# A decoder kernel on 8 cores: the front block's instructions and loads in another order

## The chip, the cores and the metric

One Trainium2 chip, all 8 cores, one sequence of the batch on each core. There is no traffic between the cores. The metric is the device time in microseconds of the slowest core.

## The reference

Per core: x (256 tokens by 256 channels) goes through three residual blocks. `_layernorm` here has no weights.

```python
x = x + memory_read(_layernorm(x))        # gelu(xn @ W_K.T @ W1.T) @ W2.T, hidden width 64
x = x + cross_attention(_layernorm(x), ctx)   # one head of 256, with biases
x = x + decoder(_layernorm(x))            # 6 layers, 16 heads of 64, window 64, rotary, gated FFN

def _L0_xattn_ref(q_in, k_v, Wq, bq, Wk, bk, Wv, bv):
    q = q_in @ Wq + bq; k = k_v @ Wk + bk; v = k_v @ Wv + bv
    sim = jnp.einsum('bid,bjd->bij', q, k) * 256 ** (-0.5)
    return jnp.einsum('bij,bjd->bid', jax.nn.softmax(sim, axis=-1), v)
```

The six layers each have a QKV product (256 to 3072), local attention, an output product and a gated feed-forward part of inner width 682.

## The kernel before, in words

There are two blocks of code, one after the other; a block ends when every engine has come to its end, so nothing of the second starts until the slowest engine has left the first. `front` (L308 on) does the memory read and the cross attention, the layer normalization that feeds the decoder, and a part of the weight preparation of layer 0. `layers` does the six layers, in an order written out by hand in lists (PE_START, ACT_START and so on). Both handle the 256 tokens as two tiles of 128.

**Weight splitting.** The QKV product takes each weight as a high and a low part. The six QKV chunks of a layer are loaded raw (`W.load`, L282, 512 KB each), and each chunk is split in two pieces of 128x512. ScalarE makes the high part (`W.split_high`, L300); GpSimd subtracts it from the raw weight (`W.split_low`, L305). Pieces 0 to 8 (FRONT_PIECES = 9) are split in the front. Pieces 9, 10, 11 are split in the first step of the layers, by the ("split", 0, p) items of ACT_START and POOL_START. Pieces 0 and 1 need raw chunk 0, pieces 2 and 3 raw chunk 1, and so on; piece 8 needs raw chunk 4.

**The front, engine by engine.** Each engine runs its own list in order.

- TensorE: `fold` (L416, W1 by W_K), `turn(0)` (L403, transposes of the normalized x), `keys(0)` (L409), the hidden product (L428), `keys(1)`, the read (L435), the product Wq by keys (L441, `wqk_ready`), `score_bias(0)` (L447), `turn(1)`, `score_bias(1)`, the scores (L459), v (L465), the transposes of the probabilities (L471), and the cross products (L477).
- ScalarE: copies of what was transposed (L484), `bias_high` (L495, 12x1620), gelu (L497), `kT` (L501), splits 0 to 3, the copy `wqk` (L506), the copies after `turn(1)`, splits 4 to 6, the two exponentials (L513), the copies `probsT` (L517), splits 7 and 8.
- VectorE: statistics and `apply` of the first normalization (L545, L552, L558), `bq_wide`, three instructions that make the rows of biases (L571, L572, L575; the last waits for `bias_high`), the residual of the read (L579), statistics and `apply(1)`, the maximum and its negative (L588, L590), `v` (L593), the residual of the cross attention (L599), statistics and `apply(2)`, which makes `res`, the input of the layers.
- GpSimd: fills, then `root(s)` (L531 and L533, the reciprocal square roots of normalization s) and the low splits: root(0), piece 0, root(1), pieces 1 to 8, root(2).
- Loads: ScalarE's queue issues wk_mem, w1t_mem, ctxT, wk. SyncE's queue issues x, the identity, w2t, bqk, the three loads of biases, raw chunk 0, wqt, wv, bv, raw chunks 1 to 3, the constants, the scales, and the rest of layer 0's weights.

In the code a wait such as `pe.wait_ge(ctx_in, 32)` holds all that stands behind it on that engine.

Of the kernel before, what the change touches and what calls it, by code (L numbers as in the profile page):

```python
# [6 lines left out]
ALU = mybir.AluOpType  # L7
# [4 lines left out]
P = 128  # L12
CORES, TOKENS, DIM = 8, 256, 256
TILES = TOKENS // P
# [45 lines left out]
FRONT_PIECES = 9  # L60
# [24 lines left out]
    ("input", 0), ("split", 0, 9), ("split", 0, 10), ("unit", 0, 0, Q), ("unit", 0, 0, K), ("unit", 0, 1, Q), ("turn", 0, 0, Q),  # L85
# [222 lines left out]
def front(nc, T, D, W):  # L308

    with ExitStack() as ctx:  # L310
# [61 lines left out]
        def _(sp):  # L372
# [25 lines left out]
        def _(pe):  # L398
# [23 lines left out]
            pe.wait_ge(ctx_in, 32)  # L422
            keys(0)
# [6 lines left out]
            keys(1)  # L430
# [3 lines left out]
            for t in range(TILES):  # L434
                pe.matmul(read_b[t][:, 0, :], hidT[:, t * P:(t + 1) * P], w2t_mem[:], start=True, stop=True).then_inc(read_ready, 1)  # L435

# [12 lines left out]
            pe.wait_ge(bq_spread, 1)  # L449
# [12 lines left out]
            pe.wait_ge(wv_in, 16)  # L462
            for t in range(TILES):
                for h in range(HALVES):
                    last = pe.matmul(v_b[:, t, :], ctxT[:, h, t * P:(t + 1) * P], wv[:, h, :], start=(h == 0), stop=(h == HALVES - 1))  # L465
            last.then_inc(v_ready, 1)
# [14 lines left out]
        def _(act):  # L481
# [12 lines left out]
            act.wait_ge(bias_in, 48)  # L494
            act.copy(bias_high[:], bias_raw[:]).then_inc(bias_high_made, 1)  # L495
# [7 lines left out]
            for piece in range(4):  # L503
                W.split_high(act, piece)
# [4 lines left out]
            for piece in range(4, 7):  # L509
                W.split_high(act, piece)  # L510
# [32 lines left out]
        def _(dve):  # L543
# [24 lines left out]

            dve.wait_ge(bias_in, 48)
# [7 lines left out]
            for t in range(TILES):  # L577
                dve.wait_ge(read_ready, t + 1)
# [694 lines left out]
```

## Time and profile before

| | |
|---|---|
| median of 2 timed runs | 438.08 us (429.66 and 446.5) |
| profiled execution, its time | 427.24 us |
| its span, slowest core | 425.4 us |
| spans of the 8 cores | 422.9 to 425.4 us |
| instructions | 8666 |

The profiled execution has a span of 425.4 us on its slowest core and 1.84 us around it. All times in the rows below are microseconds from the start of the span, and all come from this one execution. TensorE is busy for 93% of the span.

### The profile page before, as it was taken

To read this page: it belongs to the slowest core of one execution; us is meant where nothing else is said; L and a number is where in the kernel's file an instruction comes from. 1 tells how busy PE (TensorE), PEld (TensorE's weight loads), DVE (VectorE), ACT (ScalarE), POOL (GpSimd) and SP (SyncE) were. 2 spreads that over 40 slices of the span, in tenths; PEclk is the share of its full clock that TensorE was granted. 3 is DMA by queue.
4 is the path that set the end of the run, shared out by engine and by line. 5 is a ranking of instruction groups with operands and counts; after the bars stand their busy time and mean duration, and the time that the engine had idled before them with its cause. 6 is when DMAs were issued, how large, how long until landed. Compare 5 with 4: busy or idle time off the path is not lost.

```text
span 425.4 us, 8666 instructions; the slowest of 8 cores (422.9 to 425.4 us)
## 1 busy us (share of the span) xinstructions
PE 395.6 (93%) x2812; PEld 309.2 (73%) x2812; DVE 303.9 (71%) x898; ACT 289.2 (68%) x774; POOL 213.1 (50%) x206
## 2 busy tenths in 40 slices
PE   2876799999999999999999999999999999999966
PEld 2554677787777777877886877876877877787834
DVE  1556998778778688678679678689588688677411
ACT  2652587984867975867966858957849948739511
POOL 3284744966235966145876046784048693043000
PEclk9996999999999999999999999999999999999979
DMA  7996023202573202584104475003672024301000
GB/s 185 271 307 214 14 63 101 75 2 99 133 246 114 64 2 99 135 243 134 45 2 128 152 199 169 8 12 121 226 222 76 2 68 127 113 18 34 14 0 13
DMA packets 17908, 45.18 MB, mean 106 GB/s; under 512 B 3184, under 2 KB 5296, under 8 KB 17864
## 3 DMA queue, kind: packets, MB, share of 16 engines
q1 hardware_dynamic: 16776, 43.78, 34.0%
q10 hardware_dynamic: 1088, 0.85, 0.9%
q8 instruction: 23, 0.38, 0.4%
q14 instruction: 21, 0.17, 0.1%
HBM read 41.21 MB, written 0.26 MB: 97 GB/s over the span
## 4 chain that ended last, share of the span: by engine, by line
PE 74%; DVE 9%; ACT 5%; issue 3%; POOLq 0%; ACTq 0%; POOL 0%; DVEq 0%
PE ring L791 17%; PE ring L895 14%; PE acc L864 9%; PE acc L917 8%; PE ring L833 5%; PE ring L804 4%; PE mix L849 3%; PE score L822 2%; DVE with_cos L1100 2%; PE ring L903 2%; PE score L818 2%; PE ring L766 2%; DVE with_sin L1096 2%; PE mix L851 2%; ACT probs L965 1%
## 5 line engine op out<-in xcount | busy, mean ns | idle before, releaser
L305 POOL TENSOR_TENSOR weights_low<-raw_weights,weights_high 128x512 fp32r<-128x512 f32 x72 | 100.4, 1409 | 43.4 <-ACT weights_high L300 43.3
L965 ACT ACTIVATE probs<-probs,shift 128x128 f32<-128x128 f32 x192 | 75.2, 395 | 9.4 <-DVE shift L1119 9.1
L1119 DVE CUSTOM_DVE_ANT_0 probs<-score,const,query_scale 128x128 f32<-128x128 f32 x192 | 56.3, 344 | 18.5 <-PE score L823 12.3
L895 PE MATMUL ring<-weights_whole,xnT 128*128 128x342 f32 (+1 forms) x192 | 66.1, 469 | 1.9 <-ACT xnT L989 1.8
L1027 POOL TENSOR_SCALAR sums_sq<-sums_sq 128x8 f32<-128x8 f32 x48 | 15.5, 323 | 102.2 <-DVE sums_sq L1082 100.7
L791 PE MATMUL ring<-weights_high,xT_high 128*128 128x512 f32 x144 | 64.2, 446 | 1.1 <-DVE xT_low L1067 0.9
L791 PE MATMUL ring<-weights_high,xT_low 128*128 128x512 f32 x144 | 57.5, 399 | 0.0
L791 PE MATMUL ring<-weights_low,xT_high 128*128 128x512 f32 x144 | 57.4, 399 | 0.0
L947 ACT ACTIVATE with_sin<-ring 128x512 f32<-128x512 f32 x48 | 28.8, 600 | 34.2 <-PE ring L791 31.3
L895 PEld LDWEIGHTS ring<-weights_whole,xnT 128*128 128x128 f32 x192 | 35.4, 196 | 18.7 <-ACT xnT L989 4.5
L864 PE MATMUL acc<-weights_whole,oT 128*128 128x256 f32 x192 | 45.6, 385 | 0.2 <-ACT oT L981 0.2
L1082 DVE TENSOR_REDUCE sums_sq<-with_sin 128x8 f32<-128x512 f32 x48 | 32.5, 676 | 16.0 <-ACT with_sin L947 16.0
L300 ACT CAST weights_high<-raw_weights 128x512 fp32r<-128x512 f32 x72 | 43.2, 627 | 0.0
L1100 DVE TENSOR_TENSOR with_cos<-with_cos,with_sin 128x512 f32<-128x512 f32 x48 | 41.5, 866 | 0.7
L1035 POOL TENSOR_TENSOR sums_sq<-sums_sq,half 128x8 f32<-128x8 f32 x24 | 40.7, 1695 | 2.0
L1032 POOL TENSOR_TENSOR query_scale<-sums_sq,half 128x8 f32<-128x8 f32 x24 | 40.5, 1688 | 2.0
L864 PEld LDWEIGHTS acc<-weights_whole,oT 128*128 128x128 f32 x192 | 35.0, 190 | 5.7 <-issue 1.2
L965 ACT ACTIVATION_READ_ACCUMULATOR probs<-probs,shift 128x1 f32 x192 | 36.6, 191 | 0.0
L1128 DVE TENSOR_TENSOR probs<-probs,sums 128x512 f32<-128x512 f32 x48 | 35.1, 732 | 1.6
L917 PE MATMUL acc<-weights_whole,hT 128*128 128x256 f32 x144 | 35.4, 387 | 0.0
L1094 DVE TENSOR_TENSOR with_cos<-ring,tables 128x512 f32<-128x512 f32 x48 | 32.7, 681 | 0.2 <-PE ring L804 0.2
L975 ACT COPY probsT<-ring 128x512 f32<-128x512 f32 x48 | 28.0, 582 | 6.9 <-PE ring L833 6.7
(142 smaller groups left out, 796.3 us busy)
## 6 DMA issues: line engine op xcount, KB each, us to landing
raw_weights<-in_weights SPq DMA_DIRECT2D x36, 512.0 KB, 5.8
weights_whole<-in_weights SPq DMA_DIRECT2D x18, 512.0 KB, 4.0
weights_whole<-in_weights SPq DMA_DIRECT2D x12, 342.0 KB, 4.0
weights_whole<-in_weights SPq DMA_DIRECT2D x12, 340.0 KB, 4.2
v_mid<-v SPq DMA_DIRECT2D x24, 128.0 KB, 2.3
weights_whole<-in_weights SPq DMA_DIRECT2D x6, 256.0 KB, 3.9
const<-in_const SPq DMA_DIRECT2D x1, 512.0 KB, 11.2
scales<-in_qk_scales SPq DMA_DIRECT2D x1, 384.0 KB, 10.5
```

The lines of the kernel that those rows point to most:

```text
L300: act.copy(high, raw).then_inc(self.high_made, 1)
L305: eng.tensor_tensor(low, raw, high.bitcast(FP32), ALU.subtract).then_inc(self.low_made, 1)
L791: last = pe.matmul(bank("unit", m, g, c)[:], xT[a][:, h, :], w[b][:, h, :], start=(h == 0 and (a, b) == PASSES[0]), stop=(h == HALVES - 1 ...
L864: last = pe.matmul(acc[:], oT[:, PAIRS // GROUPS * g + p, :], w[:, p, :], start=(g == 0 and p == 0), stop=(g == GROUPS - 1 and p == PAIRS ...
L895: pe.matmul(out, xnT[:, h, :], w[:, h, :], start=(h == 0), stop=False)
L917: pe.matmul(acc[:], hT[:, j, :], w[j // 4][:, j % 4, :], start=(j == 0), stop=False)
L965: last = act.activation(probs[:, G % 2, h, :], probs[:, G % 2, h, :], ACT.Exp, bias=shift[:, G % 2, h:h + 1], scale=-1.0, accum_out=sums[: ...
L1032: pool.tensor_tensor(query_scale[:, g * GROUP_HEADS:(g + 1) * GROUP_HEADS], sums_sq[:, c, :], half[:], ALU.pow).then_inc(query_rooted, 1)
L1035: pool.tensor_tensor(sums_sq[:, c, :], sums_sq[:, c, :], half[:], ALU.pow).then_inc(key_rooted, 1)
L1100: dve.tensor_tensor(with_cos[:, c, :], with_cos[:, c, :], with_sin[:, c, :], ALU.add).then_inc(query_added if c == Q else key_added, 1)
L1119: dve.tensor_tensor_reduce(out=probs[:, G % 2, h, :], in0=score[h % 2][:, k % 2 * 2 + h // 2, :], in1=const[:, MASK_AT + t * P:MASK_AT + ( ...
L1128: dve.tensor_tensor(probs[:, G % 2], probs[:, G % 2], sums[:, G % 2, :].unsqueeze(2).broadcast_to([P, QUAD_HEADS, P]), ALU.mult).then_inc( ...
```

## The change

One list of instructions becomes another on each engine, and no instruction is added or taken away.

- FRONT_PIECES goes from 9 to 8, so piece 8 is split in the layers, where the lists already had a place for it on GpSimd; ACT_START gets ("split", 0, 8).
- Loads: wv, wqt, bv and raw chunk 0 go ahead of the three loads of biases; wv goes ahead of wqt.
- TensorE: the hidden product and the read go ahead of both `keys`; v goes right behind `keys`; `turn(1)` goes ahead of both `score_bias`.
- ScalarE: `bias_high` moves from ahead of gelu to behind the copies of `turn(1)`. The splits are 0 to 2, then 3 and 4 behind `bias_high`, then 5 to 7 behind the copies `probsT`.
- GpSimd: the splits begin only behind root(1) and behind `apply(1)` (a wait for `normed`).
- VectorE: the residual of the read, `apply(1)` and `v` go ahead of the three instructions that make the rows of biases.

```diff
-FRONT_PIECES = 9
+FRONT_PIECES = 8
 ACT_START = [
-    ("input", 0), ("split", 0, 9), ("split", 0, 10), ...
+    ("input", 0), ("split", 0, 8), ("split", 0, 9), ("split", 0, 10), ...
 # SyncE
             sp.dma_start(bqk[:], D["cross_bqk"]).then_inc(bqk_in, 16)
+            sp.dma_start(wv[:], halves("cross_wv")).then_inc(wv_in, 16)
+            sp.dma_start(wqt[:], halves("cross_wqt")).then_inc(wq_in, 16)
+            sp.dma_start(bv[:], D["cross_bv"].broadcast_to([P, DIM])).then_inc(bv_in, 16)
+            W.load(sp, 0, 0)
             sp.dma_start(bias_raw[:], D["bias_rows"]).then_inc(bias_in, 16)
             sp.dma_start(bias_signs[:], D["bias_signs"]).then_inc(bias_in, 16)
             sp.dma_start(sel_raw[:], D["bias_select"]).then_inc(bias_in, 16)
-            W.load(sp, 0, 0)
-            sp.dma_start(wqt[:], halves("cross_wqt")).then_inc(wq_in, 16)
-            sp.dma_start(wv[:], halves("cross_wv")).then_inc(wv_in, 16)
-            sp.dma_start(bv[:], D["cross_bv"].broadcast_to([P, DIM])).then_inc(bv_in, 16)
 # TensorE
-            pe.wait_ge(ctx_in, 32)
-            keys(0)
             ... hidden product ...
-            keys(1)
             ... read ...
+            pe.wait_ge(ctx_in, 32)
+            for m in range(HALVES):
+                keys(m)
+            pe.wait_ge(wv_in, 16)
+            ... v (8 lines, moved from behind the scores) ...
             ... product wqk ...
+            for t in range(TILES):
+                turn(1, t)
             pe.wait_ge(bq_spread, 1)
-            score_bias(0)
-            for t in range(TILES):
-                turn(1, t)
-            score_bias(1)
+            for t in range(TILES):
+                score_bias(t)
 # ScalarE
             for t in range(TILES):
                 turn(0, t)
-            act.wait_ge(bias_in, 48)
-            act.copy(bias_high[:], bias_raw[:]).then_inc(bias_high_made, 1)
             ... gelu, kT ...
-            for piece in range(4):
+            for piece in range(0, 3):
                 W.split_high(act, piece)
             ... wqk, turn(1) ...
-            for piece in range(4, 7):
+            act.wait_ge(bias_in, 48)
+            act.copy(bias_high[:], bias_raw[:]).then_inc(bias_high_made, 1)
+            for piece in range(3, 5):
                 W.split_high(act, piece)
             ... exponentials, probsT ...
-            for piece in range(7, FRONT_PIECES):
+            for piece in range(5, FRONT_PIECES):
                 W.split_high(act, piece)
 # GpSimd
             root(0)
-            W.split_low(pool, 0)
             root(1)
-            for piece in range(1, FRONT_PIECES):
+            pool.wait_ge(normed, 2 * TILES)
+            for piece in range(FRONT_PIECES):
                 W.split_low(pool, piece)
             root(2)
 # VectorE: L578 to L585 and the three lines of v move ahead of L569
```

## Rows read from the trace of the kernel before

**Rows 1.** Cores: span and mean granted TensorE clock of cores 1 and 3.
```profile
core 1: 425.4 us, clock 0.984
...
core 3: 422.9 us, clock 0.988
```

**Rows 2.** Timeline (start, duration, engine, line, what, idle before it), core 1, TensorE.
```profile
5.01 1.97 PE L416 MATMUL front_fold_wqk<-w1t_mem,wk_mem 128*128 128x64 f32 x8 [5.01 <-DMA w1t_mem<-in_mem_w1t]
...
11.89 2.08 PE L409 MATMUL front_k_probs<-ctxT,wk_cross 128*128 128x256 f32 x4 [3.80 <-DMA wk_cross<-in_cross_wk]
13.90 1.97 PE L428 MATMUL front_hid_read_score<-front_xnT,hidden_w 128*64 128x256 f32 x4
15.80 1.21 PE L409 MATMUL front_k_probs<-ctxT,wk_cross 128*128 128x256 f32 x4
...
18.10 1.96 PE L441 MATMUL front_fold_wqk<-front_kT,wqt_cross 128*128 128x256 f32 x8
...
26.39 1.89 PE L465 MATMUL front_v_b<-wv_cross,ctxT 128*128 128x256 f32 x8
...
30.02 1.03 PE L477 MATMUL front_turn_cross<-front_v,front_probsT 128*128 128x256 f32 x4
```

**Rows 3.** Timeline, core 1, VectorE in the front.
```profile
13.87 1.89 DVE L575 SCALAR_TENSOR_TENSOR bias<-bias_high,bias_signs,bias_odd 12x1620 fp32r<-12x1620 f32 x1
...
20.84 2.62 DVE L558 TENSOR_SCALAR front_xn<-x,front_moments,front_rstd 128x256 f32<-128x256 f32 x2 [1.37 <-POOL front_rstd L533]
25.72 0.42 DVE L588 TENSOR_REDUCE front_top<-front_score_b 128x1 f32<-128x256 f32 x1 [2.26 <-PE front_score_b L459]
26.18 0.15 DVE L590 TENSOR_SCALAR front_shift<-front_top 128x1 f32<-128x1 f32 x1
...
33.66 0.74 DVE L558 TENSOR_SCALAR res<-x,front_moments,front_rstd 128x256 f32<-128x256 f32 x2 [1.14 <-POOL front_rstd L533]
```

**Rows 4.** Timeline, core 1, ScalarE in the front.
```profile
8.13 0.37 ACT L484 COPY front_xnT<-front_turn_cross 128x256 f32<-128x256 f32 x1
12.21 1.54 ACT L495 CAST bias_high<-bias_raw 12x1620 fp32r<-12x1620 f32 x1 [3.70 <-DMA sel_raw<-in_bias_select]
...
20.10 0.59 ACT L506 COPY wqk<-front_fold_wqk 128x512 f32<-128x512 f32 x1
...
27.70 0.47 ACT L513 ACTIVATE front_probs<-front_hid_read_score,front_shift 128x256 f32<-128x256 f32 x1
...
29.06 1.15 ACT L300 CAST weights_high<-raw_weights 128x512 fp32r<-128x512 f32 x2
```

**Rows 5.** Timeline, core 1, GpSimd in the front.
```profile
20.78 3.81 POOL L305 TENSOR_TENSOR weights_low<-raw_weights,weights_high 128x512 fp32r<-128x512 f32 x3
...
29.77 2.49 POOL L305 TENSOR_TENSOR weights_low<-raw_weights,weights_high 128x512 fp32r<-128x512 f32 x2 [1.09 <-ACT weights_high L300]
32.60 0.22 POOL L531 TENSOR_SCALAR front_moments<-front_moments 128x2 f32<-128x2 f32 x1 [0.34 <-DVE front_moments L552]
```

**Rows 6.** Timeline, core 3, ScalarE: waits for raw chunks 1 and 4.
```profile
18.23 1.14 ACT L300 CAST weights_high<-raw_weights 128x512 fp32r<-128x512 f32 x2 [1.49 <-DMA raw_weights<-in_weights]
...
28.55 0.62 ACT L300 CAST weights_high<-raw_weights 128x512 fp32r<-128x512 f32 x1 [1.09 <-DMA raw_weights<-in_weights]
```

**Rows 7.** Timeline, core 0, TensorE in the front.
```profile
6.80 1.97 PE L416 MATMUL front_fold_wqk<-w1t_mem,wk_mem 128*128 128x64 f32 x8 [6.80 <-DMA w1t_mem<-in_mem_w1t]
...
13.93 2.01 PE L409 MATMUL front_k_probs<-ctxT,wk_cross 128*128 128x256 f32 x4
```

**Rows 8.** Timeline, first transpose of the layer block: cores 1, 0, 3 in turn.
```profile
34.99 0.45 PE L775 MATMUL ring<-const,res 128*128 128x128 f32 x1 [3.94 <-PEq L310]
...
35.62 0.30 PE L775 MATMUL ring<-const,res 128*128 128x128 f32 x1 [3.94 <-PEq L310]
...
32.87 0.30 PE L775 MATMUL ring<-const,res 128*128 128x128 f32 x1 [4.05 <-PEq L310]
```

**Rows 9.** Instructions that write `tables`, first step of the layers, min/median/max ns.
```profile
L1061 DVE TENSOR_TENSOR tables<-const,scales x8: 215/218/1310, 36.7 to 55.2; 128x64 f32<-128x64 f32 x8
```

More of the change, by code:

```diff
@@ L84 @@
 ACT_START = [
-    ("input", 0), ("split", 0, 9), ("split", 0, 10), ("unit", 0, 0, Q), ("unit", 0, 0, K), ("unit", 0, 1, Q), ("turn", 0, 0, Q),
+    ("input", 0), ("split", 0, 8), ("split", 0, 9), ("split", 0, 10), ("unit", 0, 0, Q), ("unit", 0, 0, K), ("unit", 0, 1, Q), ("turn", 0, 0, Q),
     ("unit", 0, 1, K), ("turn", 0, 0, K), ("split", 0, 11), ("exp", 0, 0, 0), ("unit", 0, 0, V), ("exp", 0, 0, 1), ("input", 1),
@@ L435, in _ @@
                 pe.matmul(read_b[t][:, 0, :], hidT[:, t * P:(t + 1) * P], w2t_mem[:], start=True, stop=True).then_inc(read_ready, 1)
+            pe.wait_ge(ctx_in, 32)
[3 more added lines that the diff above has]
+            for t in range(TILES):
+                for h in range(HALVES):
+                    last = pe.matmul(v_b[:, t, :], ctxT[:, h, t * P:(t + 1) * P], wv[:, h, :], start=(h == 0), stop=(h == HALVES - 1))
+            last.then_inc(v_ready, 1)
             pe.wait_ge(wq_in, 16)
@@ L447, in score_bias @@
                     pe.matmul(scores_b[t][:, 0, :], bq_wide[:, m, :], kT[:, m, :], start=(m == 0), stop=False)
-            pe.wait_ge(bq_spread, 1)
-            score_bias(0)
             for t in range(TILES):
                 turn(1, t)
-            score_bias(1)
+            pe.wait_ge(bq_spread, 1)
+            for t in range(TILES):
+                score_bias(t)
             pe.wait_ge(wqk_out, 1)
@@ L460, in _ @@
                 last.then_inc(score_ready, 1)
-            pe.wait_ge(wv_in, 16)
-            for t in range(TILES):
-                for h in range(HALVES):
-                    last = pe.matmul(v_b[:, t, :], ctxT[:, h, t * P:(t + 1) * P], wv[:, h, :], start=(h == 0), stop=(h == HALVES - 1))
-            last.then_inc(v_ready, 1)
             for t in range(TILES):
@@ L567, in _ @@
             dve.tensor_copy(bq_wide[:], bqk[:, 0:HALVES].unsqueeze(2).broadcast_to([P, HALVES, P])).then_inc(bq_spread, 1)
+            for t in range(TILES):
+                dve.wait_ge(read_ready, t + 1)
+                dve.tensor_tensor(x[:, t, :], read_b[t][:, 0, :], x[:, t, :], ALU.add).then_inc(read_added, 1)
+            for t in range(TILES):
+                dve.wait_ge(read_added, t + 1)
+                state(x, t)
+            aggregate(1)
+            apply(1, x, lambda t: xn[:, t, :])
+            dve.wait_ge(v_ready, 1)
+            dve.wait_ge(bv_in, 16)
+            dve.tensor_tensor(v[:], v_b[:], bv[:].unsqueeze(1).broadcast_to([P, TILES, DIM]), ALU.add).then_inc(v_out, 1)
             dve.wait_ge(bias_in, 48)
@@ L577, in _ @@
             for t in range(TILES):
-                dve.wait_ge(read_ready, t + 1)
-                dve.tensor_tensor(x[:, t, :], read_b[t][:, 0, :], x[:, t, :], ALU.add).then_inc(read_added, 1)
-            for t in range(TILES):
-                dve.wait_ge(read_added, t + 1)
-                state(x, t)
-            aggregate(1)
-            apply(1, x, lambda t: xn[:, t, :])
-            for t in range(TILES):
                 dve.wait_ge(score_ready, t + 1)
@@ L590, in _ @@
                 dve.tensor_scalar(shift[:, t:t + 1], top[:, t:t + 1], -(DIM ** -0.5), None, ALU.mult).then_inc(shifted, 1)
-            dve.wait_ge(v_ready, 1)
-            dve.wait_ge(bv_in, 16)
-            dve.tensor_tensor(v[:], v_b[:], bv[:].unsqueeze(1).broadcast_to([P, TILES, DIM]), ALU.add).then_inc(v_out, 1)
             dve.wait_ge(exp_done, TILES)
```

## The prediction

> **What bounds the kernel now.** The change touches only the front block and one piece of the layers' first step, so I read, in this order, the cores, the timelines of the four engines up to the first transpose of the layers, and the same timelines on other cores. The cores come first because the front ends at different times on them: the layer block starts at 34.99 us on core 1, at 35.62 on core 0 and at 32.87 on core 3 [rows 8]. Core 3 starts 2.12 us ahead of core 1 and ends 2.5 us ahead of it [rows 1]. A microsecond saved in the front is about a microsecond at the end, and it has to be saved on the slowest cores. Since the front is only some 35 of 425 us, all that follows is about a few tenths of a per cent; 2% of the profiled time is 8.5 us, and about 2% is what a measurement of this kernel can tell from no change.
>
> The reader should see three waits in the front of core 1. First, TensorE stands for 3.80 us until 11.89 for the load of wk, because `keys(0)` is ahead of the hidden product, which has had its operands since 8.50 [rows 2, 4]. Second, `apply(1)` takes 2.62 us for two instructions that take 0.74 at the end of the front, and GpSimd splits weights next to it [rows 3, 5]. Third, the product Wq by keys is done at 20.06, but the layers start 14.93 us later, behind softmax, cross products and a normalization [rows 2, 8]. The granted clock column reads 1.00 up to here, yet the same two products take 1.97 to 2.08 us until 15.8 and 1.0 to 1.2 from there: TensorE is at 1.2 GHz, then at 2.4 [rows 2]. I go by the durations.
>
> **The change, part by part, for core 1.** Call W the end of the product Wq by keys. I work out W after the change, and then the way from W to the layers.
>
> *Up to W.* The hidden product starts behind the copies at 8.6 and takes 1.97 at the low clock: 10.6. Gelu, an instruction of ScalarE on 256 columns, gets 0.45, an estimate from the copy of 0.37 [rows 4]. The read, two products, takes another 1.97: 13.0. Then `keys`, four products: 3.95 us low, 2.0 high. On core 1 the clock rose at about 15.9, and on core 0 the second `keys` was still at 2.01 us when it ended at 15.94 [rows 2, 7]. After the change TensorE works almost without a gap from 5.0 on, so the rise should not come later than that; 13.0 to 15.9 are my bounds. I take 15.0: half of `keys` is slow, 2.0, half is fast, 1.0, which gives 16.0. The load of wk, there at 11.89 in the old order, is now hidden. Moving v here costs four products, 1.75 us up to the next start [rows 2], 17.75; it is work that formerly stood behind the scores. Wq by keys adds 1.96: W = 19.7, against 20.06. So the wait of 3.8 us that goes is nearly all paid back: v and the second `keys` are now ahead of W, and both slow products are still slow. The bounds of the clock give W = 18.8 to 20.2.
>
> *ScalarE up to W.* Split 2 needs raw chunk 1, and on core 3 ScalarE waited for that chunk until 18.23 [rows 6]. The bytes loaded ahead of it are the same, so I leave it there; the cast ends at 18.85 and the copy `wqk` behind it is free by W. Behind this wait stand `wqk`, the copies of `turn(1)` and `bias_high`: the cover is 0.85 us, and each microsecond of lateness above it costs one. The other moved loads are hidden: wv, wqt and bv are issued earlier and used at 16.0, 17.75 and 17.8.
>
> *`apply(1)`.* It no longer meets a split, saving 1.9 us, and ends near 16.4. But `turn(1)` now comes behind W at 19.7, so this is worth nothing on the path.
>
> *From W to the exponentials.* ScalarE: `wqk` 0.65 with its handoff, two copies 0.8, then `bias_high` 1.54 [rows 4]: W + 3.0. Next VectorE's L575, which needs `bias_high`, 1.89 with a handoff [rows 3]: W + 4.95. Behind it on VectorE are the maxima. TensorE has the scores of tile 0 by W + 3.5 and of tile 1 by W + 4.4 (two pairs of transposes, eight products of 0.43 to the next start), so VectorE comes last by about 1.4 us, and this is the new wait. Two times 0.61 for maximum and negative [rows 3]: the second exponential starts at W + 6.2. Formerly it started at 27.70, that is W + 7.64 [rows 4]. ScalarE's splits 3 and 4 and the table load end at W + 5.4 and are hidden.
>
> L575 may cost more. Beside GpSimd's splits the same small VectorE instruction took 1310 ns against 215 at best [rows 9], and GpSimd does nothing while the old L575 runs. I take 1.89, because piece 3 becomes ready for GpSimd 0.57 us after L575 has begun; the bounds are 1.89 and 1.89 plus one piece of 1.27 [rows 5]. The Trainium skill, page SBUF — State Buffer, section Who interferes with whom, says that a VectorE instruction with two SBUF inputs and a GpSimd instruction that reads SBUF exclude each other for a whole instruction, whichever begins first; rows 9 agree. By that rule with GpSimd first, the forecast would be 1.3 us later; with VectorE first it stays.
>
> *From the exponentials to the layers.* The copies `probsT` end and ScalarE's last splits begin 1.36 us behind the second exponential [rows 4]: W + 7.55. Formerly two pieces were left for GpSimd, done by 32.26, and root(2), which came at 32.60, waited for VectorE [rows 5]. Now three are left: 0.71 until the first, three times 1.27, so root(2) can't start before W + 12.05. The cross products, no longer held by v, would let it start at about W + 10.2: second cross product at W + 7.65, and from there 2.58 as before (30.02 to 32.60) [rows 2, 5]. So GpSimd's queue is what is late next, by 1.85 us. From root(2) to the layers 2.39, as before [rows 5, 8]: W + 14.45, against W + 14.93.
>
> *Piece 8 in the layers.* One more cast and one more low piece in the first step: ScalarE and GpSimd then wait for what TensorE and VectorE make of the first QKV products, and GpSimd's three pieces (3.8 us) lie beside those products. Zero, and up to 1.3 if `tables` is held by the third piece too [rows 9]. What is saved: on core 3 raw chunk 4 came only at 28.55 and held root(2) up a little [rows 6].
>
> **Sum.** Core 1: 19.7 + 14.45 = 34.15 against 34.99, a gain of 0.84. Core 0: its w1t lands 1.8 us later [rows 7], so the read ends at 14.8; with the rise between 15.0 and 15.9 W is 20.6 to 21.05, and the layers start at 35.05 to 35.5 against 35.62, a gain of 0.1 to 0.6. Core 3 may even lose 1 us, which is hidden behind the others. The slowest core sets the time: I take 0.5. 427.24 - 0.5 = 426.7 us. That is against the profiled execution (span 425.4 and 1.84 around it). The timed run of 429.66 lies 2.4 above it, and the median of the two shown, 438.08, is pulled up by the run of 446.5; a gain of 0.5 is taken from whichever is the base.
>
> **The rivals.**
> 1. *The clock comes late, and it is slower.* Place: `keys` on a core whose first loads land late. TensorE now has a gap for gelu between two short products, where the old order had none between 11.89 and 20. If it stays low through `keys`, core 0 has W = 14.8 + 3.95 + 1.75 + 1.96 = 22.45 and starts the layers at 36.9, 1.3 us later than before: 428.5 us; if v is slow as well, 1.8 more: 430.3. It decides where the rise on core 0 comes after 16.1. For it: 15.94 was already seen there. Against it: TensorE has more to do before.
> 2. *The front is bound elsewhere and gains more.* If the clock rises by 13, W is 18.85 on core 1 and 19.5 on core 0, worth 1.7 on both: 425.5. If also GpSimd's tail isn't last (W + 12.6), the layers start at 31.5 to 32.1, 3.5 us early: 423.7. Against it: three pieces of 1.27 behind the same cast.
> 3. *It does nothing that shows.* The late wk was hidden on several cores already: on core 3 the layers start 2.12 us earlier with the same list. Then W moves back and forth with the loads and the time is 427.2.
> 4. *Raw chunk 1 lands later* than 19.1 and holds `wqk`: at 21 us it costs 1.9, for 428.6. The order ahead of it has equal bytes, which speaks against it.
>
> **How the numbers follow.** The forecast (gain of 0.1 to 1.7) 0.45; nothing, 0.15; late clock 0.2; more than 1.7, 0.12; raw chunk late 0.08. The range reaches from 423.7, the second rival, to 430.5: the first rival at its worst, or the forecast measured from the run of 429.66 plus 1.3. I give 423.5 to 430.5. Each case is far within 8.5 us; beyond it only a disturbance of the measurement or a mechanism I don't see could carry it: faster 0.04, same 0.92, slower 0.04.
>
> **What would show it.** In the changed profile: TensorE's hidden product at about 8.6 on core 1, not at 13.90; `keys` partly at 1.2 GHz; W near 19.7; L588 idle behind L575, not behind the scores; three low pieces in a row directly ahead of root(2), with no idle time before it; the first L775 at about 34 to 35.5. Wrong would be: VectorE's maxima released by TensorE, root(2) released by VectorE, or `tables` ending after 3.9 us behind its start.

## The result and the profile after

The changed kernel is slower by a little. Its median is 430.54 us (33 runs) against 428.65 us for the kernel before on the same chips (32 runs); the ratio is 1.0042, with an interval of 1.0032 to 1.0052, about 1.8 us. The profiled execution took 430.26 us. The forecast was 426.7, a gain of 0.5. The profiled execution of the kernel before, from which the forecast was counted, took 427.24 us, less than any of its 32 timed runs (427.87 at least). In some executions a pair of neighbouring cores takes 18 us more or worse, at a lower clock; such executions are left out of the ratios, and cores with a span from 435 us on out of the mean spans below.

| mean over the 8 cores of the profiled execution, us | before | after |
|---|---|---|
| `keys` starts / ends | 10.28 / 15.77 | 13.97 / 17.64 |
| W, end of the product Wq by keys | 18.83 | 21.45 |
| second exponential | 27.05 | 27.14 |
| second cross product starts | 29.61 | 29.78 |
| L533 of root(2) | 32.52 | 33.46 |
| first transpose of the layers | 34.61 | 35.55 |
| first scores of the layers | 47.17 | 48.49 |
| span | 424.64 | 426.68 |

Of the 2.0 us of span, 0.94 stand at the start of the layers, and the other 1.1 arise inside them. Here are, from the page of the changed kernel, its first line, TensorE's row of part 1, and TensorE's clock in 40 slices:

```profile
span 428.4 us, 8667 instructions; the slowest of 8 cores (425.2 to 428.4 us)
...
PE 399.6 (93%) x2812; PEld 313.1 (73%) x2812; DVE 303.1 (71%) x898; ACT 289.1 (67%) x774; POOL 215.6 (50%) x206
...
PEclk9986899999999999999999999999999999999969
```

The one instruction more than before is GpSimd's added wait. A slice is 10.7 us. The third, fourth and fifth read 8, 6 and 8: TensorE is held low around the change of blocks and once more behind it. The slowest core is now core 3, which had been the second fastest (its 422.9 us stand in [rows 1]):

```profile
core 3: 428.4 us, clock 0.976
```

Timeline of the changed kernel, core 3, TensorE, up to the layers and its first scores there (start, duration, engine, line, what, idle before it), which answers to [rows 2, 7, 8]:

```profile
7.28 1.97 PE L416 MATMUL front_fold_wqk<-w1t_mem,wk_mem 128*128 128x64 f32 x8 [7.28 <-DMA w1t_mem<-in_mem_w1t]
...
10.66 1.94 PE L426 MATMUL front_hid_read_score<-front_xnT,hidden_w 128*64 128x256 f32 x4 [0.55 <-ACT front_xnT L484]
...
13.15 1.19 PE L432 MATMUL front_read_cross<-w2t_mem,hidT 64*128 64x256 f32 x2 [0.56 <-ACT hidT L495]
...
15.13 3.70 PE L409 MATMUL front_k_probs<-ctxT,wk_cross 128*128 128x256 f32 x8
18.66 1.89 PE L440 MATMUL front_v_b<-wv_cross,ctxT 128*128 128x256 f32 x8
20.39 1.89 PE L447 MATMUL front_fold_wqk<-front_kT,wqt_cross 128*128 128x256 f32 x8
...
29.10 2.05 PE L477 MATMUL front_read_cross<-front_v,front_probsT 128*128 128x256 f32 x4
30.94 1.68 PE L477 MATMUL front_turn_cross<-front_v,front_probsT 128*128 128x256 f32 x4
36.56 0.45 PE L774 MATMUL ring<-const,res 128*128 128x128 f32 x1 [3.94 <-PEq L310]
...
49.32 2.08 PE L817 MATMUL score<-kT,qT 64*128 64x128 f32 x16 [0.77 <-ACT kT L958]
```

The reader should see that `keys` takes 3.70 us for both halves: it lies at 1.2 GHz almost to its end at 18.8 (it takes 3.78 where all of it is slow, and 1.99 where all of it is fast). Over the eight cores it takes 3.37 to 3.78. Ahead of it the two handoffs through ScalarE leave gaps of 0.55 and 0.56 us, where the order before had one longer gap and then none. The cross products take 2.05 and 1.68, against 1.13 and 1.03 before, and the first scores 2.08. On core 0 the same scores are at the high clock:

```profile
48.79 1.16 PE L817 MATMUL score<-kT,qT 64*128 64x128 f32 x16 [0.77 <-ACT kT L958]
```

Behind W, VectorE of the changed kernel, core 3, which answers to [rows 3]:

```profile
17.75 0.73 DVE L558 TENSOR_SCALAR front_xn<-x,front_moments,front_rstd 128x256 f32<-128x256 f32 x2 [1.15 <-POOL front_rstd L533]
20.59 0.69 DVE L579 TENSOR_TENSOR front_v<-front_v_b,bv 128x512 f32<-128x512 f32 x1 [2.10 <-PE front_v_b L440]
21.19 0.91 DVE L582 CAST select<-sel_raw 12x768 fp32r<-12x768 f32 x1
22.03 2.07 DVE L583 TENSOR_SCALAR bias_odd<-bias_raw,bias_signs 12x1620 f32<-12x1620 f32 x1
...
24.98 1.96 DVE L586 SCALAR_TENSOR_TENSOR bias<-bias_high,bias_signs,bias_odd 12x1620 fp32r<-12x1620 f32 x1 [0.88 <-ACT bias_high L508]
26.86 0.41 DVE L590 TENSOR_REDUCE front_top<-front_score_b 128x1 f32<-128x256 f32 x1
```

And GpSimd, same core, which answers to [rows 5]:

```profile
20.42 4.82 POOL L305 TENSOR_TENSOR weights_low<-raw_weights,weights_high 128x512 fp32r<-128x512 f32 x3 [2.70 <-ACT weights_high L300]
25.45 3.83 POOL L305 TENSOR_TENSOR weights_low<-raw_weights,weights_high 128x512 fp32r<-128x512 f32 x2 [0.22 <-ACT weights_high L300]
30.16 3.71 POOL L305 TENSOR_TENSOR weights_low<-raw_weights,weights_high 128x512 fp32r<-128x512 f32 x3 [0.88 <-ACT weights_high L300]
34.17 0.22 POOL L531 TENSOR_SCALAR front_moments<-front_moments 128x2 f32<-128x2 f32 x1 [0.31 <-DVE front_moments L552]
```

The maximum starts directly behind the rows of biases and waits for nothing, as forecast. The three pieces stand in a row ahead of root(2), as forecast, but end at 33.87, and root(2) then waits 0.31 for VectorE, so on this core both are about equally late; on five others root(2) follows the pieces at once.

Last, the stretch that ends with `keys` and those around the change of blocks, core 3 (stretch, its length, busy time of PE, PEld, DVE, ACT, POOL, granted clock, DMA share, GB/s):

```profile
16.00:20.00 4.00, 4.00 (x14) 3.26 (x14) 1.30 (x5) 1.07 (x3) 0.95 (x2) 1.00 1.08 284
...
28.00:32.00 4.00, 3.81 (x11) 2.79 (x12) 0.65 (x2) 2.87 (x8) 3.12 (x4) 0.61 0.96 331
32.00:36.00 4.00, 0.62 (x3) 0.13 (x1) 2.12 (x7) 0.00 (x0) 2.80 (x4) 0.93 0.82 275
36.00:40.00 4.00, 2.52 (x7) 1.96 (x8) 2.12 (x5) 1.93 (x4) 1.56 (x2) 0.50 0.47 134
40.00:44.00 4.00, 4.00 (x14) 3.15 (x13) 2.96 (x5) 1.20 (x2) 3.39 (x4) 0.69 0.40 163
44.00:48.00 4.00, 2.86 (x14) 1.87 (x14) 3.90 (x7) 1.40 (x3) 2.62 (x3) 1.00 0.00 0
48.00:52.00 4.00, 3.23 (x22) 2.70 (x23) 3.87 (x9) 1.44 (x4) 2.15 (x3) 0.67 0.03 6
```

The clock is low at 29 to 32, at 36 to 42 and, a third time, in the first scores. This last fall is on five cores (1, 3, 4, 6, 7). Their first scores take 2.00 to 2.08 us, and their spans end 391.65 to 391.92 us behind the start of the layers. On the other three cores the spans end 389.98 to 390.01 behind it, and on all eight cores before 389.70 to 390.42, with scores of 1.16:

```profile
45.05 1.16 PE L818 MATMUL score<-kT,qT 64*128 64x128 f32 x16 [0.77 <-ACT kT L959]
```

That row is core 3 of the kernel before. So the loss inside the layers lies on the five cores. It is not only in this execution: those five have a mean clock of 0.976, and in the 33 timed runs of the changed kernel 183 of 256 cores have 0.976 or less, with a mean span of 427.2 us against 425.9 for the other 73. Of the kernel before, 51 of 660 cores are that low in the experiments' runs.

### The profile page after: what moved, and what is told of

Its sections match the earlier page's. It is cut to its first block, busy times and chain, and to the rows that moved or that the text cites. A ratio compares the mean times of both kernels' runs of the same rounds, so it can differ in the third digit from the quotient of the medians.

```text
span 428.4 us, 8667 instructions; the slowest of 8 cores (425.2 to 428.4 us)
## 1 busy us (share of the span) xinstructions
PE 399.6 (93%) x2812; PEld 313.1 (73%) x2812; DVE 303.1 (71%) x898; ACT 289.1 (67%) x774; POOL 215.6 (50%) x206
## 4 chain that ended last, share of the span: by engine, by line
PE 76%; DVE 8%; ACT 4%; issue 3%; POOLq 0%; POOL 0%; ACTq 0%; DVEq 0%
PE ring L790 18%; PE ring L894 14%; PE acc L863 9%; PE acc L916 8%; PE ring L832 5%; PE ring L803 4%; PE mix L848 3%; PE score L821 2%; PE score L817 2%; PE ring L902 2%; PE ring L765 2%; PE mix L850 2%; DVE with_cos L1099 2%; ACT probs L964 1%; DVE with_sin L1095 1%
## 5 line engine op out<-in xcount | busy, mean ns | idle before, releaser
L305 POOL TENSOR_TENSOR weights_low<-raw_weights,weights_high 128x512 fp32r<-128x512 f32 x72 | 103.2, 1449 | 33.8 <-ACT weights_high L300 33.8
L1026 POOL TENSOR_SCALAR sums_sq<-sums_sq 128x8 f32<-128x8 f32 x48 | 14.5, 303 | 102.8 <-DVE sums_sq L1081 101.3
L1099 DVE TENSOR_TENSOR with_cos<-with_cos,with_sin 128x512 f32<-128x512 f32 x48 | 40.4, 843 | 0.7
L790 PEld LDWEIGHTS ring<-weights_high,xT_high 128*128 128x128 f32 x144 | 27.9, 194 | 7.2 <-DVE xT_low L1066 1.5
```

The source lines that it names most:

```text
L305: eng.tensor_tensor(low, raw, high.bitcast(FP32), ALU.subtract).then_inc(self.low_made, 1)
L790: last = pe.matmul(bank("unit", m, g, c)[:], xT[a][:, h, :], w[b][:, h, :], start=(h == 0 and (a, b) == PASSES[0]), stop=(h == HALVES - 1 ...
L1099: dve.tensor_tensor(with_cos[:, c, :], with_cos[:, c, :], with_sin[:, c, :], ALU.add).then_inc(query_added if c == Q else key_added, 1)
```

## The experiments

Each figure below is a mean over eight cores of one profiled execution; the comparison of times goes by the mean span of the cores of the timed runs, less that of the kernel before on the same chip ("against before"). Its standard error is 0.13 to 0.34 us (0.25 to 0.29 for experiments 1 to 4, for which no ratio is given). Two kernels that differ by less than about 0.5 us are not told apart. A ratio goes by the slowest core, has its interval, and need not move by as much as the mean span. "The second exponential" is the start of the second of ScalarE's two exponentials. The changed kernel itself, repeated, is the yardstick:

> The changed kernel again, unaltered, on the chip of this batch, so that the others of the batch have a direct comparison, and to see how often its cores show each pattern. All theories: Wq by keys ends at 21.4 on the mean of the cores, layers start near 35.5, mean span of undisturbed cores near 426.8 us; keys take 3.4 to 3.8 us on all cores.

Measured: +1.88 us, ratio 1.003 (1.0004 to 1.0057); W 20.99, layers at 35.33. `keys` took 3.39 to 3.78 us on seven cores and 1.99 on core 2, which was not expected.

**1. Is it the clock (e1)?** Two small products fill the gaps ahead of and behind the hidden product.

```diff
 for t in range(TILES): turn(0, t)
+pe.matmul(v_b[:, 0, 0:P], wk_mem[:, 0, 0:P], wk_mem[:, 0, 0:P], start=True, stop=True)
 ... hidden product ...
+pe.matmul(v_b[:, 0, 0:P], wk_mem[:, 0, 0:P], wk_mem[:, 0, 0:P], start=True, stop=True)
```

> The changed kernel with two extra products of TensorE (128x128x128, into a PSUM bank that is not yet in use) in the two gaps of about 0.55 us ahead of the hidden product and ahead of the read; their results are overwritten. Theory (the clock): TensorE stays at 1.2 GHz through the keys because the early stretch has gaps; with them filled the clock rises earlier, the four products of the keys take 2.0 to 3.0 us instead of 3.7, the product Wq by keys ends about 1 us earlier, near 20.5 on most cores, and the time is 0.997 to 0.999 of the changed kernel's. Rival (only the order: keys and v now stand ahead of Wq by keys): the keys take 3.7 us as before, Wq by keys ends at 21.4 or some tenths later, time 1.000 to 1.001 of the changed kernel's, 1.004 to 1.005 of the kernel before.

TensorE, core 3:

```profile
11.99 0.80 PE L429 MATMUL front_v_b<-wk_mem 128*128 128x128 f32 x2
12.72 0.76 PE L434 MATMUL front_read_cross<-w2t_mem,hidT 64*128 64x256 f32 x2
13.31 0.59 PE L434 MATMUL front_hid_read_score<-w2t_mem,hidT 64*128 64x256 f32 x2
13.84 1.99 PE L409 MATMUL front_k_probs<-ctxT,wk_cross 128*128 128x256 f32 x8
```

With more work added, `keys` takes 1.99 us on six of eight cores. W is 19.67, 1.3 to 1.8 earlier, the layers start at 34.20, and the span is +1.16, 0.7 less than the changed kernel, with a standard error of 0.3. The fillers do not always help: in the four kernels that have them (e1, and f1, f2, f3 below) `keys` took 1.99 on 17 of 32 cores, and in the seven profiled executions with the same order and no fillers on 3 of 56. The gaps hold the clock low, and the slow `keys` is one part of the loss; e5 below gains as much from the order alone.

**2. The order of TensorE undone (e2): `keys` back around the hidden product.** The rest of the change stays.

```diff
+keys(0)
 ... hidden product ...
+keys(1)
 ... read ...
-for m in range(HALVES): keys(m)
```

> The changed kernel with only the order of keys, hidden product and read put back: keys(0), hidden product, keys(1), read, then v. Theory (clock): TensorE has no gap from the landing of wk near 10 us on, its clock rises by 16, Wq by keys ends near 20.7 (the 18.8 of before plus 1.75 for v), layers start 0.7 us earlier than in the changed kernel, time 1.002 of the kernel before. Rival (the wait for wk costs more than the clock): the hidden product starts 2 to 4 us later, the second normalization is late, and the time is 1.005 or more.

W came 1.4 to 1.9 us earlier (19.56), yet the second exponential stayed at 26.87, the layers at 35.47, and the span at +1.97. VectorE, core 5:

```profile
19.88 1.25 DVE L582 CAST select<-sel_raw 12x768 fp32r<-12x768 f32 x1
21.06 2.07 DVE L583 TENSOR_SCALAR bias_odd<-bias_raw,bias_signs 12x1620 f32<-12x1620 f32 x1
23.16 2.79 DVE L586 SCALAR_TENSOR_TENSOR bias<-bias_high,bias_signs,bias_odd 12x1620 fp32r<-12x1620 f32 x1
25.88 0.41 DVE L590 TENSOR_REDUCE front_top<-front_score_b 128x1 f32<-128x256 f32 x1
```

Once W is early, VectorE's rows are the bound. They take 1.25, 2.07 and 2.79 us beside GpSimd's splits; the last took 1.89 beside an idle GpSimd before [rows 3].

**3. v back behind the scores (e3)**, on TensorE, and on VectorE behind the maxima.

```diff
-for t, h: last = pe.matmul(v_b[:, t, :], ctxT[...], wv[...])   # ahead of wqk
+for t, h: last = pe.matmul(v_b[:, t, :], ctxT[...], wv[...])   # behind the scores
```

> The changed kernel with v put back behind the scores on TensorE and behind the maxima on VectorE. Theory (v ahead of Wq by keys is on the path): Wq by keys ends 1.75 to 1.9 us earlier (near 19.6), everything behind it moves with it, the layers start 1.2 to 1.8 us earlier, time 0.996 to 0.997 of the changed kernel's, 1.000 of the kernel before. Rival (v early is free, the cross products would wait for v otherwise): layers start at the same time within 0.5 us.

No gain: W 20.78, layers 35.07, +2.22 us. On core 1, the one with an early W (17.29), the wait for kT and that for raw chunk 1 show (TensorE, then ScalarE). The chunk held the copy `wqk` until 18.94:

```profile
15.32 1.96 PE L442 MATMUL front_fold_wqk<-front_kT,wqt_cross 128*128 128x256 f32 x8 [1.08 <-ACT front_kT L499]
```

```profile
18.42 0.62 ACT L300 CAST weights_high<-raw_weights 128x512 fp32r<-128x512 f32 x1 [0.66 <-DMA raw_weights<-in_weights]
```

From the end of `keys` to W there are 3.05 us without v on seven cores, because TensorE waits 1.08 for `kT`. On core 7 there are 4.84, as the product Wq by keys itself is at the low clock there (3.75 us). With v there are 3.45 at the high clock and 3.6 to 4.4 where a part of v is low. In the mean it is 3.3 without v, and 3.8 and 3.65 with it in the two executions of the changed kernel: v ahead of W costs some 0.4 to 0.5 us, not its own 1.75.

**4. `bias_high` early (e4)**, right behind `kT` and ahead of splits 0 to 2.

```diff
 ... kT ...
+act.wait_ge(bias_in, 48)
+act.copy(bias_high[:], bias_raw[:]).then_inc(bias_high_made, 1)
 for piece in range(0, 3): W.split_high(act, piece)
 ... wqk, turn(1) ...
-act.wait_ge(bias_in, 48)
-act.copy(bias_high[:], bias_raw[:]).then_inc(bias_high_made, 1)
```

> The changed kernel with bias_high moved on ScalarE to right behind kT, ahead of the splits 0 to 2, where ScalarE is idle for 1 to 2 us until Wq by keys is done. Theory (the rows of biases stand ahead of the maxima on VectorE and on ScalarE ahead of the exponentials): the maxima are then released by TensorE's scores, the second exponential starts 1.2 us earlier after Wq by keys (4.4 to 5.0 us behind it instead of 5.7), and the layers start 0.8 to 1.3 us earlier unless GpSimd's three pieces hold root(2); time 0.997 to 0.998 of the changed kernel's. Rival (another wait ends last anyway): the exponentials gain less than 0.4 us.

The second exponential comes 4.58 us behind W on four cores, so there VectorE's wait for `bias_high` goes. The layers do not come earlier (35.25) and the span is worst of all, +2.74. GpSimd, core 0:

```profile
19.86 12.17 POOL L305 TENSOR_TENSOR weights_low<-raw_weights,weights_high 128x512 fp32r<-128x512 f32 x8 [4.15 <-ACT weights_high L300]
32.01 0.21 POOL L531 TENSOR_SCALAR front_moments<-front_moments 128x2 f32<-128x2 f32 x1
```

All eight pieces now stand in a row up to root(2), on seven cores: GpSimd is the bound in place of VectorE, and the earlier exponentials buy nothing. The span is 0.9 above the changed kernel's (standard error 0.3), with the layers starting at the same time. In the profiled execution seven cores have slow first scores (1.64 to 2.08 us), not five, which accounts for some 0.4 us at 1.7 a core (an estimate from the spans above); the rest stays open.

**5. `keys(0)` between the hidden product and the read (e5)**, so that it covers gelu.

```diff
 ... hidden product ...
+keys(0)
 ... read ...
-for m in range(HALVES): keys(m)
+keys(1)
```

> The changed kernel with keys(0) between the hidden product and the read, so that TensorE has real work while gelu runs, with nothing added; keys(1) stays behind the read. Theory (the gap for gelu is what keeps TensorE at 1.2 GHz): the clock rises by 16, keys(1) and v run at 2.4 GHz, Wq by keys ends near 20 (the read is 0.5 us later, but the 0.55 us gap is gone and about 1 us of slow products becomes fast), mean span 0.5 to 1 us less than the changed kernel's. Rival (the first gap, between the transposes and the hidden product, or the total work so far decides): keys(1) still takes 1.9 us, Wq by keys ends 0.5 us earlier at most, from the filled gap alone.

W 20.04, layers 34.80, +1.05 us, ratio 1.0018 (0.9999 to 1.0037): like e1, with nothing added. `keys(1)` took 1.13 us on five cores and 2.07 on three, so on five the clock had risen by then. Against the repeated changed kernel on the same chip this is 0.8 us less.

**6. TensorE as in e2, and the biases early (i2)**: their loads ahead of wv, `bias_high` ahead of `kT`, the rows of biases ahead of v on VectorE.

```diff
 ... gelu ...
+act.wait_ge(bias_in, 48)
+act.copy(bias_high[:], bias_raw[:]).then_inc(bias_high_made, 1)
 ... kT, splits 0 to 2, wqk, turn(1) ...
-act.wait_ge(bias_in, 48)
-act.copy(bias_high[:], bias_raw[:]).then_inc(bias_high_made, 1)
-for piece in range(3, 5): W.split_high(act, piece)
+for piece in range(3, 6): W.split_high(act, piece)
```

> e2_keys (keys around the hidden product as before) with the rows of biases out of the way: their loads ahead of wv, bias_high between gelu and kT, VectorE's three instructions ahead of v, piece 5 ahead of the exponentials. In e2_keys Wq by keys ended 1.9 us earlier than in the changed kernel, but the second exponential started 7.3 us behind it, with VectorE at the rows of biases until then (2.8 us for L575's counterpart beside GpSimd's splits, 1.9 without). Theory (the clock's gain was eaten by the rows of biases): the second exponential starts 4.6 to 5.6 us behind Wq by keys, near 24.5, layers start near 32, mean span 1.5 us or more under that of e2_keys relative to before, that is 0.3 us above to 1.5 us under the kernel before. Rival (raw chunk 1 near 18.5 and GpSimd's row of pieces hold it): layers start later than 33.5, mean span 1 us or more above the kernel before.

W 19.68, second exponential 6.6 behind it and not 4.6 to 5.6, layers 34.70, +1.25 us: the rival's numbers. VectorE, core 4:

```profile
20.47 2.06 DVE L580 TENSOR_SCALAR bias_odd<-bias_raw,bias_signs 12x1620 f32<-12x1620 f32 x1
22.57 2.80 DVE L583 SCALAR_TENSOR_TENSOR bias<-bias_high,bias_signs,bias_odd 12x1620 fp32r<-12x1620 f32 x1
```

`bias_high` was there (made by 16.50 on this core), and the two instructions are still at 2.06 and 2.80: it is GpSimd beside them, not the wait, that keeps VectorE.

**7. The loads in their old order (i1)**, all else as changed.

```diff
-wv, wqt, bv, W.load(sp, 0, 0)
 bias_raw, bias_signs, sel_raw
+W.load(sp, 0, 0), wqt, wv, bv
```

> The changed kernel with SyncE's loads in the order of before. Theory (the order of the loads isn't where the loss is): keys still take 3.4 to 3.8 us and end near 17.6, Wq by keys ends at 21.4, the mean span is 1.5 to 2.1 us above the kernel before, as in the changed kernel. Rival (the new order brings raw chunk 0 and the biases late and costs time): mean span less than 1.3 us above the kernel before.

+1.99 us, ratio 1.0042 (1.0025 to 1.0059), the same as the changed kernel. The order of the loads has no part that shows.

**8. The repairs together.** f1 is e1 with the early biases of i2. f2 is f1 with v late as in e3. h1 is f2 without the two added products.

```diff
 # f2 against f1: on TensorE and on VectorE
-... v ...          # behind keys, and ahead of the maxima
+... v ...          # behind the scores, and behind the maxima
 # h1 against f2
-pe.matmul(v_b[:, 0, 0:P], wk_mem[:, 0, 0:P], wk_mem[:, 0, 0:P], start=True, stop=True)   # both
```

> The changed kernel with the two small extra products in the gaps, the loads of biases ahead of wv again, bias_high on ScalarE between gelu and kT, the rows of biases on VectorE between the second normalization and v, and the split of piece 5 ahead of the exponentials instead of behind them, so that GpSimd has two pieces left behind the softmax instead of three. Theory (clock, then the rows of biases, then GpSimd's tail, one behind the other): Wq by keys ends near 19.6, the second exponential starts 4.6 to 5.1 us behind it (5.7 in the changed kernel), root(2) 10.3 to 11 us behind it instead of 12, layers start near 32.5 to 33, about 2.5 to 3 us earlier than in the changed kernel, mean span near 424. Rival (the layers give it back: their first step waits for weight pieces, or the clock falls there instead): layers start early and the span falls by less than 1.5 us.

> As f1_best, with v behind the scores on TensorE and behind the maxima on VectorE. Theory (v ahead of Wq by keys costs its 1.75 us once nothing else is late): Wq by keys ends near 18, layers start 1 us or more earlier than in f1_best. Rival (raw chunk 1 near 18.3, the second normalization near 18, or v in the way of the transposes of the probabilities then end last): within 0.5 us of f1_best or later.

> f2_best without its two extra products: the same instructions as the kernel before, in another order. Theory (the extra products are worth the clock in the keys, about 1 us): mean span 423.6 to 424.6 us, between f2_best (423.3) and the kernel before (425.0), time 0.997 to 1.000 of the kernel before. Rival (raw chunks 0 and 1 near 18 us hold ScalarE and GpSimd whatever the clock): mean span as f2_best within 0.3 us.

Measured: f1 -1.09 us, ratio 0.9988 (0.997 to 1.0006); f2 -1.76, 0.9967 (0.9946 to 0.9987); h1 -1.13, 0.9973 (0.9944 to 1.0002). The layers start at 32.70, 33.42 and 34.27. f2's theory missed: W is 20.59 and not near 18, and its layers start 0.7 us later than f1's, so these profiles do not show why its timed span is the lower one. `keys` takes 3.78 us on all cores of h1 and 1.99 on three of f2's. The difference of the two spans is 0.6 with a standard error of 0.3, on two chips, and only agrees with e1.

**9. Can the clock be kept up at the change of blocks?** 7, 4 and 9 products into v's bank behind the cross products, in the kernel before, in the changed one and in f2.

```diff
+for _ in range(7):
+    pe.matmul(v_b[:, 0, :], wk[:, 0, 0:P], ctxT[:, 0, :], start=True, stop=True)
```

> The kernel before with seven extra products (128x128x256 each, 3.05 us in all at 2.4 GHz) on TensorE behind the cross products, where it otherwise stands idle for about 4 us until the layers start; their results are used by nobody. Theory (TensorE's clock falls in that gap, and part of the loss is paid in the layers' first step): layers start at the same time, TensorE is at 2.4 GHz during the first products or falls later, the way from the first transpose of the layers to the first scores is 11.2 to 11.8 us instead of 12.2 to 12.95, mean span of undisturbed cores 0.5 to 1.5 us under the kernel before (425.0). Rival (the clock doesn't matter there, VectorE's chain is as long): the mean span is within 0.3 us of the kernel before.

> The changed kernel with four such products behind the cross products (1.75 us at 2.4 GHz, 3.5 us at 1.2). Theory (in the changed kernel TensorE falls to 1.2 GHz while it waits for the exponentials, stays there over the start of the layers for 10 us and falls a second time near the first scores, on 5 of 8 cores; this costs 1 to 2.4 us behind the start of the layers): the second fall goes away on most cores and the mean span drops by 1 to 2 us from 426.9. Rival (the second fall depends on what TensorE does in the first step of the layers itself): the fall at the first scores stays as frequent and the mean span changes by less than 0.4 us.

> f2_best with nine such products behind the cross products (3.9 us at 2.4 GHz). Theory: TensorE stays at 2.4 GHz into the layers, first transpose to first scores 11.2 to 11.8 us, no second fall, mean span 421 to 422.3 us against 423.3 of f2_best; time 0.990 to 0.994 of the kernel before. Rival: as with the others, within 0.4 us of f2_best, or later since nine products end behind the normalization when the clock is low.

Measured: g1 +0.28 us, ratio 1.0017 (0.9999 to 1.0036); g2 +1.61, 1.006 (1.0037 to 1.0083); f3 +0.12, 1.0034 (1.0007 to 1.006), that is 1.9 worse than f2 (on another chip; standard error 0.3), though its layers start 1.1 us earlier (32.35). Stretches of f3, core 0:

```profile
36.00:40.00 4.00, 3.85 (x17) 2.78 (x15) 4.00 (x7) 0.89 (x2) 3.77 (x4) 1.00 0.85 293
40.00:44.00 4.00, 1.48 (x8) 0.95 (x8) 3.06 (x6) 1.68 (x3) 2.28 (x2) 0.93 0.33 133
44.00:48.00 4.00, 3.23 (x20) 2.75 (x20) 3.60 (x10) 1.61 (x5) 2.60 (x3) 0.50 0.00 0
48.00:52.00 4.00, 4.00 (x18) 3.25 (x17) 2.09 (x7) 1.79 (x8) 2.83 (x3) 0.72 0.10 23
```

The clock stayed at 1.00 over the change of blocks and fell at 44 instead, in work that fills TensorE. On every core of f3 the granted clock first reads low at 41.3 to 45.7 us. From the start of the layers to the end it is 392.6 us in the mean, against 390.7 in f2. The low stretch was moved, not removed, and to a dearer place.

**10. The part of the change on GpSimd, without the rest.** The kernel before, with the low splits behind `apply(1)`, eight pieces (h2) or seven (h3) in the front. ScalarE's splits are spread to suit: 0 and 1 ahead of `wqk`, 2 to 5 behind the copies of `turn(1)`, the rest (6 and 7, or 6) behind `probsT`, and piece 8 (or 7 and 8) in ACT_START. This diff leaves ScalarE's lines out. TensorE, VectorE and the loads are those of before.

```diff
-FRONT_PIECES = 9
+FRONT_PIECES = 8
 root(0)
-W.split_low(pool, 0)
 root(1)
-for piece in range(1, FRONT_PIECES):
+pool.wait_ge(normed, 2 * TILES)
+for piece in range(FRONT_PIECES):
```

> The kernel before with only GpSimd's part of the change and a matching spread of the high parts: no low split ahead of the second normalization, a wait for apply(1), FRONT_PIECES 8, high parts 0 and 1 behind kT, 2 to 5 behind the copies of turn(1), 6 and 7 behind probsT. TensorE, VectorE and the loads as before. Theory (the kernel before loses 1.9 us in apply(1) on the path, since the splits hold it): apply(1) takes 0.74 instead of 2.62, the second exponential starts about 2 us earlier (near 25.3 on the mean of the cores, from 27.05), but GpSimd now has eight pieces of 1.27 in a row from 20.5 to 21 on, so root(2) starts near 31 to 31.5 and the layers near 33.3 to 33.6, 1 us earlier than before; mean span 0.8 to 1.2 us under the kernel before. Rival (the layers or GpSimd give all of it back): mean span within 0.3 us of the kernel before.

> As h2_front8 with FRONT_PIECES 7: piece 7 goes to the layers, where the high part stands ahead of piece 8. Theory (GpSimd's row of pieces is what ends last in h2_front8): root(2) starts 1.0 to 1.3 us earlier, mean span another 0.5 to 1 us lower. Rival (the first step of the layers waits for the fourth piece on GpSimd, whose roots come behind it): the layers start earlier, but the way to the first scores grows by as much, and the span stays within 0.3 us of h2_front8.

Measured: h2 -1.47 us, median 427.13 against 429.1, ratio 0.995 (0.9932 to 0.9967): faster than both kernels. h3 -1.51, 0.997 (0.9952 to 0.9988). VectorE of h2, core 0:

```profile
18.78 0.74 DVE L558 TENSOR_SCALAR front_xn<-x,front_moments,front_rstd 128x256 f32<-128x256 f32 x2 [1.16 <-POOL front_rstd L533]
21.78 0.42 DVE L588 TENSOR_REDUCE front_top<-front_score_b 128x1 f32<-128x256 f32 x1 [2.26 <-PE front_score_b L459]
```

`apply(1)` takes 0.74 instead of 2.62 [rows 3], and here the path runs through it: the second exponential comes at 24.41 (27.05 before), the layers start at 31.97 (34.61). The 2.6 us rest on one execution of the kernel before: g1, whose instructions are the same up to the cross products, had the second exponential at 25.85, with `apply(1)` at 1.67 on four cores and 2.62 on four. At the end 1.5 us arrive; five of h2's eight cores have first scores of 1.76 to 2.08 us. What ScalarE's new spread gives was not taken apart from what GpSimd's gives. h3 starts the layers 0.57 earlier still, at 31.40, and gains nothing. GpSimd has a fourth piece in the layers, and on three cores (1, 3, 5) VectorE then waits 1.55 us for GpSimd (0.94 and 0.30 on cores 7 and 4, nothing on the others; core 1: GpSimd, then VectorE):

```profile
32.49 5.00 POOL L305 TENSOR_TENSOR weights_low<-raw_weights,weights_high 128x512 fp32r<-128x512 f32 x4 [3.25 <-ACT weights_high L300]
```

```profile
42.43 0.69 DVE L1107 TENSOR_TENSOR with_cos<-with_cos,sums_sq 128x512 f32<-128x512 f32 x1 [1.55 <-POOL sums_sq L1035]
```

## Why the prediction was wrong, step by step

*Up to W: the bound of the clock's rise failed.* I put the rise between 13.0 and 15.9, because "the rise should not come later" when TensorE works almost without a gap. It came behind `keys` on five cores (3.78 us for it), as late as 19, and within `keys` on the other three, at 18.7 on core 3 (3.37 to 3.70). W was 21.45 in the mean, not 19.7 (core 1: 21.36). That is rival 1, to which I gave 0.2: its figures for core 0 were W = 22.45 and layers at 36.9; core 3, whose first loads came late (7.28), had 22.28 and 36.56, and core 0 21.69 and 35.49. e1 shows that the gaps of 0.55 us matter. (By its own terms the early bound of the clock gives 13.0 + 2.0 + 1.75 + 1.96 = 18.7, not 18.8 or 18.85; nothing hangs on it.)

*The wait for wk was read from one core.* The 3.80 us of core 1 [rows 2] was the longest of the eight; the others waited 0.32 to 1.76, mean of all 1.3. So what the new order could win was a third of what I saw. W moved by +1.3 on core 1, where I had -0.4, by +2.7 on core 0, where my figures come to +1.6 to +2.1, and by +2.6 in the mean. For core 3 I allowed a loss of 1 us "hidden behind the others": its layers start 3.7 us later, and it is now the slowest. Its first load came 1.0 us later in this execution (7.28 against 6.29); the rest was not taken apart further.

*v ahead of W* was mis-sized: 1.75 forecast, some 0.4 to 0.5 measured in the mean (e3), as the wait for `kT`, which the sum left out, covers the rest.

*ScalarE up to W* held: no wait for raw chunk 1 held `wqk` in the changed kernel, and it did so in e3, core 1, where W was early. The order of the loads was worth nothing that shows (i1).

*`apply(1)`, "worth nothing on the path".* True with `turn(1)` behind a late W. In the order before it is on the path (h2), and my one core hid a part of its price: on cores 0, 2, 6 and 7 of the kernel before the granted clock falls at 22.0 to 22.9, while TensorE waits for `apply(1)`. There the second exponential comes 8.7 to 8.9 us behind W, on the other four 7.6.

*From W to the exponentials* held: the maxima stand behind the rows of biases, and the second exponential comes at W + 5.7 against W + 6.2. L586 took 1.89 to 1.96 on every core, as the 1.89 I chose; the upper bound was seen too, 2.79 in e2. The Trainium skill, page SBUF — State Buffer, section Who interferes with whom, has it that a VectorE instruction with two SBUF inputs and a GpSimd instruction that reads SBUF exclude each other for a whole instruction. The traces agree: 2.80 against 1.89 is 0.91 more, less than one piece of 1.27. What I had not priced is that the other two rows, which ran at 12 to 16 us beside an idle GpSimd before, now also lie beside the splits (`bias_odd` 1.05 to 2.06). Here they hid behind the wait for `bias_high`; in e2 and i2 VectorE has no idle time between them and the maxima, and they took back the earlier W.

*From the exponentials to the layers* held: W + 14.1 against W + 14.45. Before it was W + 15.8 in the mean, so behind W the new order gained 1.7 us of the 2.6 that W lost. GpSimd's three pieces are last on five cores; on the other three (3, 4, 6) root(2) waits 0.3 to 0.5 us for VectorE, which I had named as a sign of being wrong: the cross products run at 1.2 GHz there, and I had them as before (1.03 for the second, [rows 2]).

*The layers as a fixed cost: failed.* I carried the gain at the start of the layers to the end. From there to the end it is 390.0 us in the mean before and 391.1 after, over half of the loss in these two executions. The mark is the first scores at 2.0 to 2.1 us on five cores; their spans end 1.6 to 1.9 us later, counted from the start of the layers, than those of the other three. What decides whether the clock falls again there was not found: it falls too where TensorE's gap was filled (g2, f3) and where the layers start early (h2, on five cores).

The sum: my 34.15 to 35.5 for the start of the layers was 33.88 to 36.56, and +1.1 came on top. Of the 3.8 us between 426.7 and the median of 430.54, 1.4 is the base (428.65, where I counted from 427.24), 0.5 the gain that did not come, and 1.9 the loss.

## What to carry to other kernels

Read a wait on all cores before paying for its removal; the one on the slowest core may be the exception. Price each small VectorE instruction by what GpSimd does at its new place, and try the cheap parts of a change alone: here GpSimd's list, with ScalarE's splits to suit, gained 1.5 us, and the whole change lost 1.9. In this kernel two gaps of half a microsecond early in the front kept TensorE at 1.2 GHz through the four products behind them, and the change of blocks, where it stands idle anyway, was the cheaper place for the low clock.

## What was not expected of the hardware

- The granted clock column read 1.00 at 16 to 20 us of the changed kernel's core 3, while `keys`, at half speed, took 3.70 us until 18.8. Early in these spans durations must be read, not the column.
- More work made it faster: two more products of TensorE took `keys` from 3.78 to 1.99 us on 17 of 32 cores, and 0.6 to 0.7 us (give or take 0.3) off the span (e1, f2 against h1).
- Keeping TensorE busy over the change of blocks kept the clock at 1.00 there and brought it to 0.50 at 44 to 48 us, at a cost of 1.9 us (f3 against f2).
- `bias_odd` and the row behind it, on 12 partitions only, grow by 1.0 and 0.9 us beside GpSimd's 128-partition splits, whose pieces grow from 1.27 to 1.6.
